# Up and gate products interleaved with the first eight attention blocks of a transformer layer

### What is the reference?

```python
xn = layernorm(x)                                   # x: 4 x 4096 x 1024, bf16
q, k, v = heads(xn @ Wq.T + bq), heads(xn @ Wk.T + bk), heads(xn @ Wv.T + bv)
q, k = rope(q), rope(k)                             # 16 heads of 64
s = merge(softmax(q @ k.T / 8) @ v) @ Wo.T + bo

# act_qdq: round to 16 bits with one scale, from the absolute maximum of the WHOLE tensor
# lpbq_dequant: weights rounded to 4 bits in blocks of 32 (3072 x 1024)
xq   = act_qdq(xn)
up   = act_qdq(xq @ lpbq_dequant(w_up).T)
gate = act_qdq(xq @ lpbq_dequant(w_gate).T)
gate = act_qdq(gate * round16(sigmoid(gate)))
f    = act_qdq(gate * up) @ lpbq_dequant(w_down).T
out  = x + s * silu(f)
```

### What does the change do?

The up and gate work is cut into 264 jobs: 72 "T" (transpose one weight tile) and 192 "A" (one product of 128x512). Each uses one half of P3. The first 17 jobs run before attention; the other 247 (180 A, 67 T) are spread over the 256 steps of the first eight attention blocks, at most one per step. Up to block 8 attention accumulates in P2 alone, so each of these blocks waits at its start for the copy of the one before. The gate pass moves to blocks 9 to 16 (6 tiles per block), the product pass to 17 to 26 (5 per block), the last rounding to 27 to 30 (12 per block). Transposes write bf16. During the job blocks, dequantization and the normalization of attention outputs share GpSimd and VectorE in a fixed order, and outputs of the first two head pairs go to o_first and are moved to o_attn later.

```diff
+START = 3
+MIX = 8
-GATE_AT, GATE_N = 1, 6
-PROD_AT, PROD_N = 9, 4
-OUT_AT, OUT_N = 22, 6
+GATE_AT, GATE_N = 9, 6
+PROD_AT, PROD_N = 17, 5
+OUT_AT, OUT_N = 27, 12
...
+    jobs = [("T", 0)]
+    for k in range(NUG):
+        if k + 1 < NUG:
+            jobs.append(("T", place["g", k + 1]))
+        for a in range(4):
+            jobs.append(("A", 4 * k + a))
+            if a == 1 and down_beside(k) is not None:
+                jobs.append(("T", place["d", down_beside(k)]))
+    NJ = len(jobs)
+    job_no = {job: i for i, job in enumerate(jobs)}
+    J0 = job_no["A", 4 * START - 1] + 1
+    NST = MIX * NK
+    job_step = {i: (i - J0) * NST // (NJ - J0) for i in range(J0, NJ)}
+    job_of = {st: i for i, st in job_step.items()}
...
+        def job(i):
+            kind, n = jobs[i]
+            bank = P3[:, (i % 2) * 512:(i % 2 + 1) * 512]
+            if i >= 2:
+                pe.wait_ge(S_("job_copied"), i - 1)
+            if kind == "T":
+                pe.wait_ge(S_("dq_back"), n + 1)
+                for c in range(ND):
+                    m = pe.transpose(bank.bitcast(BF16)[:, c * 128:(c + 1) * 128],
+                                     wdq[n % 3][:, c * 128:(c + 1) * 128], ident)
             else:
+                k, a = divmod(n, 4)
+                pe.wait_ge(S_("job_copied"), job_no["T", place["g", k]] + 1)
+                for c in range(ND):
+                    m = pe.matmul(bank, wT[k % 3][:, c, :], x_q[:, c, a * 512:(a + 1) * 512],
+                                  start=(c == 0), stop=(c == ND - 1))
+            m.then_inc(S_("job_pe"), 1)
...
         for g in range(NG):
...
-            acc = (P2, P3)[ci % 2]
+            acc = P2 if ci < MIX else (P2, P3)[ci % 2]
             pe.wait_ge(S_("exp_done"), g + 1)
             if g + 2 < NG:
                 pair_ready(g + 2)
                 scores(g + 2)
-            if j == 0 and ci >= 2:
-                pe.wait_ge(S_("o_copied"), ci - 1)
+            if j == 0 and ci >= 1:
+                if g in job_of:
+                    job(job_of[g])
+                if ci <= MIX:
+                    pe.wait_ge(S_("o_copied"), ci)
+                elif ci == MIX + 1:
+                    pe.wait_ge(S_("job_copied"), NJ)
+                else:
+                    pe.wait_ge(S_("o_copied"), ci - 1)
...
+            if g in job_of and not (j == 0 and ci >= 1):
+                job(job_of[g])
```

ScalarE copies a job two steps later, behind that step's exponential:

```diff
+                if g - 2 in job_of:
+                    job_copy(job_of[g - 2])
-                if 0 <= ci - GATE_AT < NP // GATE_N and j % 5 == 2 and j < 5 * GATE_N:
+                if GATE_AT <= ci < GATE_END and j % 5 == 2 and j < 5 * GATE_N:
```

More of the change, by code:

```diff
@@ L37 @@
 NUG = 2 * NI
-GATE_AT, GATE_N = 1, 6
-PROD_AT, PROD_N = 9, 4
-OUT_AT, OUT_N = 22, 6
+START = 3
[3 more added lines that the diff above has]
+OUT_AT, OUT_N = 27, 12
+GATE_END, PROD_END, OUT_END = (a + -(-NP // n) for a, n in
+                               ((GATE_AT, GATE_N), (PROD_AT, PROD_N), (OUT_AT, OUT_N)))
 def build_core():
@@ L105, in build_core @@
     mrow = sb("mrow", [1, 256], F32)
+    srow = [sb(f"srow{i}", [128, 8], F32) for i in range(2)]
     Z0, Z1, Z2, Z3, Z4 = 65536, 32768, 49152, 32768, 22528
@@ L135, in build_core @@
     wdq = [at(f"wdq{i}", [128, 1024], BF16, o4 + 16384 + i * 2048) for i in range(3)]
-    eb = [at(f"eb{i}", [128, 1024], F32, o3 + i * 4096) for i in range(4)]
-    wT = [at(f"wT{i}", [128, ND, 128], BF16, o3 + 16384 + i * 2048) for i in range(3)]
+    eb = [at(f"eb{i}", [128, 512], F32, o3 + i * 2048) for i in range(6)]
+    wT = [at(f"wT{i}", [128, ND, 128], BF16, o3 + 26624 + i * 2048) for i in range(3)]
+    rbc_m = [at(f"rbc_m{i}", [128, QB], F32, o3 + 12288 + i * 2048) for i in range(2)]
+    o_first = at("o_first", [128, 2, TOK], BF16, o3 + 16384)
     wdT = at("wdT", [128, NI, D], BF16, o2)
@@ L148, in build_core @@
     rbc = [at(f"rbc{i}", [128, QB], F32, o4 + 12288 + i * 2048) for i in range(2)]
-    srow = [at(f"srow{i}", [128, 8], F32, o4 + 16384 + i * 32) for i in range(2)]
     obf = [at(f"obf{i}", [128, PW], BF16, o3 + 16384 + i * 2048) for i in range(4)]
@@ L197, in wsrc @@
         return wd[r * 128:(r + 1) * 128, c * 1024:(c + 1) * 1024]
+    jobs = [("T", 0)]
[12 more added lines that the diff above has]
+    job_of = {st: i for i, st in job_step.items()}
+    step_of_T = {q: job_step.get(job_no["T", q], -1) for q in range(NQ_W)}
     def reduce_and_spread(eng, name, col, n, row, src_off, m, dst):
@@ L213, in reduce_and_spread @@
                       allow_slow_non_contiguous=True).then_inc(S_(name + "_spread"), 16)
+    tile_behind = lambda ci: min(q for q in range(NQ_W) if step_of_T[q] >= NK * (ci + 1) + 10)
+    tiles = lambda ci, at_, n: range(n * (ci - at_), min(NP, n * (ci - at_ + 1)))
     def sp_program():
@@ L268, in load_pair, with store_gu @@
             sp.dma_start(vpair[b], v_scr[pp]).then_inc(S_(f"pair_in{b}"), 16)
+        def store_gu(n):
+            k, a = divmod(n, 4)
+            j = k % NI
+            sp.wait_ge(S_("job_copied"), job_no["A", n] + 1)
+            sp.dma_start((up_scr, gate_scr)[k // NI][j * 128:(j + 1) * 128, a * 512:(a + 1) * 512],
+                         eb[n % 6]).then_inc(S_(f"gu_out{n % 6}"), 16)
         sp.wait_ge(S_("kq_pe"), NU)
@@ L272, in sp_program @@
         load_pair(0)
-        load_pair(1)
[L276 to L283, removed]
+        sp.wait_ge(S_("bound_dve"), 3)
+        sp.dma_start(red_scr[8:9, 0:16], nkq[0:16, 14:15]).then_inc(S_("bsum_out"), 16)
+        store_gu(0)
+        store_gu(1)
+        sp.wait_ge(S_("bsum_out"), 16)
+        sp.dma_start(scal[0:1, 32:48], red_scr[8:9, 0:16]).then_inc(S_("bsum_in"), 16)
+        store_gu(2)
+        store_gu(3)
+        sp.wait_ge(S_("bound_dve"), 5)
+        sp.dma_start(red_scr[9:10, 0:8], scal[0:1, 56:64]).then_inc(S_("bound_out"), 16)
+        store_gu(4)
+        store_gu(5)
+        sp.wait_ge(S_("bound_out"), 16)
+        sp.dma_start(scbc[:, 8:16], red_scr[9:10, 0:8].broadcast_to((128, 8)),
+                     allow_slow_non_contiguous=True).then_inc(S_("bound_in"), 16)
+        load_pair(1)
+        for n in range(6, 4 * NUG):
+            i = job_no["A", n]
+            if i >= J0 and job_step[i] >= NQ * NK + 2 and job_step[job_no["A", n - 1]] < NQ * NK + 2:
+                sp.wait_ge(S_("pv_done"), NQ)
+                load_pair(2)
+            store_gu(n)
+        for k in range(6):
+            sp.wait_ge(S_(f"gu_out{k}"), 16 * (4 * NUG // 6))
         reduce_and_spread(sp, "gu", nrm[:, 0:2], 2, 0, 6, 4, scbc[:, 2:6])
+        sp.wait_ge(S_("pv_done"), MIX)
+        load_pair(MIX // NQ + 1)
         rows = lambda t: slice((t // 2) * 128, (t // 2 + 1) * 128)
@@ L324, in sp_program @@
         for t in range(4):
+            if t == 3:
+                sp.wait_ge(S_("norm_mul"), 2 * MIX)
             load_gate(t)
-        for ci in range(NBLK):
-            if ci % NQ == 0 and 1 <= ci // NQ and ci // NQ + 1 < PAIRS:
+        for ci in range(MIX + 1, NBLK):
+            if ci % NQ == 0 and ci // NQ + 1 < PAIRS:
                 sp.wait_ge(S_("pv_done"), ci)
                 load_pair(ci // NQ + 1)
-            if 0 <= ci - GATE_AT < NP // GATE_N:
-                for t in range(GATE_N * (ci - GATE_AT), GATE_N * (ci - GATE_AT + 1)):
+            if GATE_AT <= ci < GATE_END:
+                for t in tiles(ci, GATE_AT, GATE_N):
                     store_t1(t)
@@ L342, in sp_program @@
                     reduce_and_spread(sp, "m4", nrm[:, 2:3], 1, 2, 11, 2, scbc[:, 6:8])
-                for t in range(PROD_N * (ci - PROD_AT), PROD_N * (ci - PROD_AT + 1)):
+                for t in tiles(ci, PROD_AT, PROD_N):
                     store_t2(t)
@@ L353, in sp_program @@
                     reduce_and_spread(sp, "m5", nrm[:, 3:4], 1, 3, 14, 2, scbc[:, 16:18])
-                for t in range(OUT_N * (ci - OUT_AT), OUT_N * (ci - OUT_AT + 1)):
+                for t in tiles(ci, OUT_AT, OUT_N):
                     store_o(t)
@@ L412, in back, with norm_sums, norm_out, norm_rows @@
                 .then_inc(S_("dq_back"), 1)
+        def norm_sums(ci):
+            b = ci % 2
+            pool.wait_ge(S_("o_copied"), ci + 1)
+            pool.dma_start(srow[b][0:64, :],
+                           ev[b][64:65, 0:QB].rearrange("o (p k) -> o p k", k=8)) \
+                .then_inc(S_("sum_in"), 16)
+            pool.dma_start(srow[b][64:128, :],
+                           ev[b][0:1, QB:2 * QB].rearrange("o (p k) -> o p k", k=8)) \
+                .then_inc(S_("sum_in"), 16)
+        def norm_out(ci):
+            b = ci % 2
+            pool.wait_ge(S_("norm_rcp"), ci + 1)
+            pool.dma_start(rcp_scr[b], srow[b]).then_inc(S_("rcp_out"), 16)
+        def norm_rows(ci):
+            b = ci % 2
+            rb = rbc_m[b] if ci < MIX else rbc[b]
+            pool.wait_ge(S_("rcp_out"), 16 * (ci + 1))
+            for h in range(2):
+                pool.dma_start(rb[64 * h:64 * h + 64, :],
```

(179 more changed lines are left out.)

64 lines of the change are left out of this document (23 added, 41 removed).

### Where does the old version spend its time?

How to read it: one execution, slowest core, us unless ns; L and a number is a source line. 1 busy time by engine, 2 the same in 40 slices (tenths; PEclk the granted TensorE clock), 3 DMA queues, 4 the chain that set the end, 5 groups by cost and what they waited for, 6 DMA issues and landing times.

```text
span 2189.9 us, 27033 instructions; the slowest of 8 cores (2161.9 to 2189.9 us)
## 1 busy us (share of the span) xinstructions
PE 1909.5 (87%) x8960; PEld 681.4 (31%) x8960; DVE 1274.6 (58%) x1534; ACT 1473.7 (67%) x1571; POOL 521.3 (24%) x452
## 2 busy tenths in 40 slices
PE   5698999868888888877777899999999999999998
PEld 2343333334443344222112222222222222224443
DVE  4574877847777776388888488767623322202223
ACT  7562444324333333999999999999999999981000
POOL 0000001447666675021211022211112111210000
PEclk9899999889999999999999999999999999999999
DMA  6742211386666665255656389787745645512331
GB/s 165 228 127 72 79 63 54 104 270 210 181 186 199 193 192 164 88 182 182 217 178 226 122 252 297 236 273 209 216 89 183 192 146 178 164 44 68 116 116 63
DMA packets 155497, 357.09 MB, mean 163 GB/s; under 512 B 49886, under 2 KB 74466, under 8 KB 153058
## 3 DMA queue, kind: packets, MB, share of 16 engines
q1 hardware_dynamic: 136866, 300.55, 43.1%
q0 software_dynamic: 18496, 54.81, 9.2%
HBM read 208.24 MB, written 146.93 MB: 162 GB/s over the span
## 4 chain that ended last, share of the span: by engine, by line
ACT 50%; PE 26%; DMA 11%; DVE 8%; POOL 3%; issue 2%; SPq 0%; DVEq 0%; POOLq 0%; ACTq 0%
ACT pt L722 47%; PE P L617 8%; PE P L498 7%; PE P L476 4%; DMA wnat<-wg 3%; POOL wdq L410 3%; PE P L633 2%; DMA wnat<-wu 2%; DVE amx L925 2%; DVE wnat L880 2%; ACT gtmp L728 2%; DMA wnat<-wd 2%; DVE sE L871 2%; DMA v_scr<-vst 2%; PE P L559 2%
## 5 line engine op out<-in xcount | busy, mean ns | idle before, releaser
L722 ACT ACTIVATE pt<-P,scbc 128x1024 bf16<-128x1024 f32 x1024 | 1051.0, 1419 | 0.7 <-PE P L574 0.7
L572 PE MATMUL P<-ktq 64*128 64x512 bf16 x1024 | 381.9, 373 | 126.7 <-ACT pt L722 51.8
L598 PE MATMUL P<-pt,vpair 128*128 128x512 bf16 x1024 | 398.9, 390 | 0.5 <-ACT pt L722 0.4
L574 PE MATMUL P<-ktq 64*128 64x512 bf16 x1024 | 396.6, 388 | 0.0
L600 PE MATMUL P<-pt,vpair 128*128 128x512 bf16 x1024 | 388.6, 379 | 0.0
L559 PE MATMUL P<-x_q,wT 128*128 128x512 bf16 x1536 | 354.3, 388 | 0.0
L572 PEld LDWEIGHTS P<-ktq 64*128 64x128 bf16 x1024 | 95.0, 93 | 603.0 <-issue 603.0
L702 ACT ACTIVATE eb<-P 128x1024 f32<-128x1024 f32 x96 | 98.4, 1025 | 251.8 <-PE P L559 217.2
L1060 DVE COPY ev<-P 128x1024 f32<-128x1024 f32 x32 | 39.2, 1224 | 286.1 <-PE P L600 286.1
L559 PEld LDWEIGHTS P<-x_q,wT 128*128 128x128 bf16 x1536 | 150.6, 100 | 172.7 <-issue 14.6
L402 POOL TENSOR_TENSOR wnat<-wnat,sFx 128x1024 f32<-128x1024 f32 x72 | 137.5, 1910 | 209.4 <-DVE sFx L875 208.7
(11 more groups left out here) (103 smaller groups left out, 2187.7 us busy)
## 6 DMA issues: line engine op xcount, KB each, us to landing
gin<-t_scr SPq DMA_DIRECT2D x96, 512.0 KB, 7.7
up_scr<-eb SPq DMA_DIRECT2D x48, 512.0 KB, 5.0
gate_scr<-eb SPq DMA_DIRECT2D x48, 512.0 KB, 4.0
gin<-gate_scr SPq DMA_DIRECT2D x48, 512.0 KB, 4.6
t_scr<-gout SPq DMA_DIRECT2D x48, 512.0 KB, 2.9
gout<-up_scr SPq DMA_DIRECT2D x48, 512.0 KB, 8.8
t_scr<-gtmp SPq DMA_DIRECT2D x48, 512.0 KB, 5.8
v_scr<-vst SPq DMA_DIRECT2D x32, 384.0 KB, 4.1
```

Source lines behind the costliest of these rows:

```text
L572: pe.matmul(sc[:, 0:QB], b[0:64, j * 128:(j + 1) * 128], b[0:64, q0:q0 + QB], start=True, stop=True, tile_position=(0, 0))
L574: pe.matmul(sc[:, QB:2 * QB], b[64:128, j * 128:(j + 1) * 128], b[64:128, q0:q0 + QB], start=True, stop=True, tile_position=(64, 0)).then_ ...
L598: pe.matmul(acc[:, 0:QB], vb[:, j, 0:128], pt[j % 4][:, 0:QB], start=(j == 0), stop=(j == NK - 1))
L722: act.activation(pt[j % 4], (P0, P1)[j % 2], AF.Exp, bias=scbc[:, 8 + pp:9 + pp], scale=0.125)._wait_ge(S_("score_pe"), g + 1) \
```

### How fast was the old version?

| | before |
|---|---|
| time, median of 3 runs | 2185.36 us (2185.14 to 2231.7) |
| the profiled execution: time, span | 2191.03 us, 2189.9 us |
| PE busy | 1909.5 us (87%) |
| ACT busy | 1473.7 us (67%) |
| DVE busy | 1274.6 us (58%) |
| POOL busy | 521.3 us (24%) |
| last chain, by engine | ACT 50%, PE 26%, DMA 11%, DVE 8% |
| last chain, by line | ACT exponential (L722) 47%; PE down L617 8%, keys and queries L498 7% |
| 1300 to 1350 us (product pass) | 299 GB/s, DMA share 0.98, DVE busy 42.31 us |
| 1500 to 1700 us (attention) | ACT busy 200.00 us, PE busy 184.74 us, clock 1.00 |
| 600 to 840 us (up and gate) | PE busy 196.15 us, ACT busy 88.58 us, clock 0.99 |

### What did the forecast say?

PE was taken to bound the mixed blocks (about 578 us) and ScalarE attention alone; attention ending at 1856 instead of 1961 us is 105 us less, against 5 us allowed at the end: 2083 us, range 2045 to 2125.

### What happened to the run time?

Run time went down by 4.5%.

The changed kernel takes 2087.51 us (median), against 2185.36 us before. The ratio is 0.9549, with a 95% interval of 0.9519 to 0.9579: 4.5% faster. The forecast was 2083 us with a range of 2045 to 2125 us.

What follows compares the result with a forecast made beforehand.

Steps and rivals of the forecast that it cites:

- The mixed blocks: Jobs beside the first eight attention blocks: PE the bound, 315 + 43 + 195 = 553 us plus waits and switching, about 578 us.
- accumulator waits and switching: In the mixed blocks: some 15 us for eight waits for the single accumulator and 10 us for switching kinds of matmuls.
- The eight waits for the single accumulator: In the mixed blocks, PE waits for the single accumulator eight times, some 15 us in all.
- ScalarE was put at 430 us: In the mixed blocks ScalarE has roughly 430 us of work, less than PE's about 578 us.
- The start of attention: After the first 17 jobs, which take about 40 us, attention starts near 455 us.
- The other 24 blocks: Behind the mixed blocks: 24 blocks at 32.3 us and 48 tanh of 1 us, 823 us, ending at 1856 us.
- the crowded last pass: Last pass at 12 tiles per block wants some 290 GB/s, where the profile's highest is 299; 5 us allowed at the end.
- The strongest way to the other side: Elementwise passes slip, accumulator copies come late, mixed steps take 2.6 us instead of 2.25 (90 us): end at about 2190 us.

### Why was the prediction right?

The main cause of the 4.5% is that TensorE's idle time went. The up and gate products ran alone before attention, while TensorE was busy for 83% of that stage, and then 256 attention steps took 1.005 us each at ScalarE's pace, of which TensorE needs 0.86 us. Now both run together with TensorE busy for 100% of the time from 500 to 1000 us, and TensorE has 96% of the chain that ended last in the mixed blocks, where it had 8% of it in the old stage. With the products put back ahead of attention, and the rest of the change kept, the kernel took 2219 to 2240 us instead of 2087 us. That is more than the change gains, since this kernel is also 34 to 54 us slower than the one before: its stage, its attention and its end are 9, 19 and 22 us longer.

**The account.** By the steps of the trace after the change (1.73 us for a product of 128x512, 0.44 us for a transposed tile, 0.86 us for an attention step), TensorE needs 192 x 1.73 + 72 x 0.44 = 364 us for the products and 256 x 0.86 = 220 us for eight blocks of attention, 584 us in all. Before, the stage took 470 us and the eight blocks, without their tanh, 257 us: 727 us, 143 us more than TensorE needs, 106 in the stage (86 of them idle by the profile, the rest slower matmuls) and 37 in attention. Now the same work lasts from 407.4 to 1015.5 us, 608 us; of the 24 us above the need, 13 lie in the first 17 jobs and 11 in the mixed blocks. That is 119 us less. The stage started 6 us earlier, which the change does not explain: the cores of the kernel before start it anywhere between 400.7 and 414.6 us. On the slowest core 19 us were lost at the end and about 3 us in the blocks between; 119 + 6 - 19 - 3 = 103 us, as the spans show (2189.9 to 2086.4 us).

**Which idle time it was.** Three quarters of the 143 us lay in the old stage, not in the attention steps. There TensorE waited for dequantized weight tiles: 62 us at the transposes. Cutting GpSimd's first multiply and VectorE's rounding to 32 of 1024 columns took 36 us from the kernel before and nothing from the changed one. The one large stop of the old stage, 21 us during a burst of loads for attention, was no cause: with these loads spread, the stop went, the waits for tiles grew, and the kernel took 1.003 of the time. What else delayed tiles was not shown. The chain that ended last points at the loads of weight tiles, 33% of the old stage, each of which is issued only when its buffer comes free.

**Step by step.**
- The mixed blocks were forecast at 578 us with TensorE as the bound, from 0.76 us for an attention step, 1.75 us for a product and 0.64 us for a transpose, and 25 us for accumulator waits and switching. They took 572 us (443.3 to 1015.5 us). The mechanism was right, and the closeness of the number is luck, since the terms were off in ways that cancelled. 67 transposed tiles at 0.44 us are 29 us, not 43: the next matmul starts 0.54 us after the first of a tile, and 0.1 us of that is a change of kind that a step has anyway. An attention step without pause costs 0.86 us, not 0.76, since the change back from values to scores takes 0.32 us where two value matmuls are 0.22 us apart: 26 us in 256 steps, where 10 us had been put down for such changes. The eight waits for the single accumulator were put at 15 us; the trace has one, of 1.2 us, at the end of the last mixed block, because at every other boundary a job runs while the accumulator is copied. What is left, some 10 us, lies mostly at the start, in waits before 465 us (2.8 us for the first exponentials, 4.3 us for ScalarE's copies) and in matmuls at a lower clock behind them.
- ScalarE was put at 430 us in these blocks; it was busy at 76% of 572 us, 436 us, and so never the bound.
- The start of attention was forecast at 455 us and came at 443.3 us: the first 17 jobs took 36 us, not 40, and they began 6 us sooner.
- The other 24 blocks were forecast at 823 us and took 823 us (1015.5 to 1838.6 us). Here too errors cancel: a block without a pass takes 32.1 us, not 32.3, and inside is a wait of 7 us that had not been seen: the first tanh of the gate pass comes behind VectorE's move of o_first, which waits for GpSimd's normalization of the block before.
- The end was given 5 us for the crowded last pass and lost 19 us. This is the term that was mis-sized most. The down projection waited 16.5 us for the rounded tensor and then lost 2.5 us at a lower clock. Without the 24 MB of loads of that pass the end was 229 us again, as before the change, instead of 248 us. But the crowding that the forecast named, some 290 GB/s wanted where 299 was the most seen, is only a part: with its loads the pass took 134 us, 5 us more than four blocks. What the forecast left out is that the pass could not begin with its block, but 27 us later, when the maximum of the product pass had gone through DRAM, and that 16 us for a store and a load follow its last tile. Either a shorter pass or an earlier start would have hidden this by these numbers; only the first was tried.
- The strongest way to the other side, 2.6 us per mixed step and late copies of accumulators, did not come: the average step is 572/256 = 2.23 us, and TensorE's one wait for an accumulator is 1.2 us.
- In the total, attention ended 17 us sooner than forecast (1838.6 instead of 1856 us) and the end took 14 us more than allowed. So the match of 2083 us with 2087.5 us is in part luck; the forecast's own terms, 2185 less 105 plus 5, give 2085 us.

### What carries over to other kernels?

Read from the rows how long each stage keeps the engine that bounds it really at work; a stage that looks bound by TensorE, busy for 83% of it, may have TensorE on only 8% of the chain that ended last, and putting it beside a stage bound by another engine hides the cause without finding it. Price the joint stage by adding TensorE's own starts, switches included. The work that is pushed later by such a move then meets the end with less time: lay it out on the clock, with what must pass before its first tile (here 27 us for a maximum) and after its last (here 16 us for a store and a load), and not by its bytes per block alone.

### What did the runs show of the hardware that was not expected?

- The longest wait of a stage can be free. The stop of 20.8 us in the kernel before vanished, and the stage stayed at 467 us against 470, with more waits for tiles in its place.
- The rounding pass on VectorE (128x1024, fp32) takes 0.68 us where it starts just behind GpSimd's multiply (1.90 us from 705.94 us) and 2.23 us where such a multiply overlaps it; lines of one stretch of the kernel before:

```profile
699.44 1.92 POOL L402 TENSOR_TENSOR wnat<-wnat,sFx 128x1024 f32<-128x1024 f32 x1
699.69 2.23 DVE L880 TENSOR_SCALAR wnat<-wnat 128x1024 f32<-128x1024 f32 x1
...
707.89 0.68 DVE L880 TENSOR_SCALAR wnat<-wnat 128x1024 f32<-128x1024 f32 x1
```

  It ends 0.56 us after GpSimd's multiply does. The Trainium skill, page "SBUF — State Buffer", section "Who interferes with whom", says that a VectorE instruction in a two-port mode, which this kind can enter, and a GpSimd instruction exclude each other for their whole length. The trace agrees: VectorE starts second, and its pass is longer by 1.55 us, about the rest of GpSimd's (1.67 us).
- A wait of TensorE is paid for again in the next matmuls, at a lower clock. In the down projection of the changed kernel the first 96 matmuls took 23.38 us behind the wait of 16.5 us, and 20.88 us in the run without that wait. The granted clock of the first stretch was 0.89, a mean over the levels of 1.2 and 2.4 GHz:

```profile
1855.50:1879.00 23.50, 23.47 (x98) 10.11 (x99) 0.20 (x1) 2.31 (x2) 6.72 (x9) 0.89 0.78 250
```

  It was 1.00 in the run without the wait. The Trainium skill, page "TensorE: Matmul & The Clock Gate", section "What's actually happening", names these two levels and says that idling leads to the lower one; the trace agrees.
